# The depthwise stage's context and band loads on ScalarE's queue in place of SyncE's

## The diff under test

For the first three images the context loads and the band loads of the depthwise stage are issued by ScalarE's program in place of SyncE's. The first level's context and bands are issued at the start of the step, behind the wait for `mixed`; the bands of the second and third level are issued behind the wait for the convolution of the level before, ahead of that level's gelu. The wait for the banded matrices in DRAM moves to ScalarE too. SyncE keeps the gates' load and all loads of the last image. Sizes, buffers and the number of transfers stay.

```diff
+        def load_context(eng, b, u, q):
+            eng.dma_start(cin[0][u][:, :, CPAD:CPAD + W], group(ctxd, b, q)).then_inc(ctx_in[u], 16)
+        def load_band(eng, b, l, u, q):
+            eng.dma_start(band(b, l, u).rearrange("p n q -> p (n q)"),
+                          toep[l][ds(q, 1)].rearrange("k p c t -> p (k c t)")).then_inc(band_in[l][u], 16)
...
# SyncE
                 def depthwise_begin(b):
                     sp.dma_start(gates, gated[b].rearrange("l h w -> h l w")).then_inc(gates_in, 16)
-                    if b == 0:
-                        for l in range(3):
-                            sp.wait_ge(bands_out[l], 16 * H + 1)
                 def depthwise(b, i):
+                    if b < LAST:
+                        return
                     j = b * IT + i
                     for l in range(3):
                         yield (0, 4, 7)[l]
                         for u in range(2):
                             q = 2 * i + u
-                            if b < LAST and l == 0:
-                                sp.wait_ge(mixed[u], j + 1)
-                            else:
-                                sp.wait_ge(dw_p[u], 3 * j + l + (1 if b == LAST else 3))
+                            sp.wait_ge(dw_p[u], 3 * j + l + 1)
                             if l == 0:
-                                sp.dma_start(cin[0][u][:, :, CPAD:CPAD + W], group(ctxd, b, q))\
-                                    .then_inc(ctx_in[u], 16)
-                            sp.dma_start(band(b, l, u).rearrange("p n q -> p (n q)"),
-                                         toep[l][ds(q, 1)].rearrange("k p c t -> p (k c t)"))\
-                                .then_inc(band_in[l][u], 16)
+                                load_context(sp, b, u, q)
+                            load_band(sp, b, l, u, q)
...
# ScalarE
+                def depthwise_begin(b):
+                    if b == 0:
+                        for l in range(3):
+                            act.wait_ge(bands_out[l], 16 * H + 1)
                 def depthwise(b, i):
                     j = b * IT + i
+                    if b < LAST:
+                        yield 0
+                        for u in range(2):
+                            act.wait_ge(mixed[u], j + 1)
+                            load_context(act, b, u, 2 * i + u)
+                            load_band(act, b, 0, u, 2 * i + u)
                     for l in range(3):
                         yield 3 + 3 * l
                         for u in range(2):
                             act.wait_ge(dw_p[u], 3 * j + l + 4)
+                            if b < LAST and l < 2:
+                                load_band(act, b, l + 1, u, 2 * i + u)
                             if l == 0:
                                 act.wait_ge(mixed[u], j + 1)
```

More of the change, by code:

```diff
@@ L1064, in _ @@
                 act.sem_inc(right_entries, 2)
-                drive(act, meet, step, lambda: None, {"modulate": ln_and_exp, "close": ln_and_exp},
+                drive(act, meet, step, lambda: None, {"depthwise": depthwise_begin, "modulate": ln_and_exp, "close": ln_and_exp},
                       {"conv_norm": norm, "shift": shift, "conv_shift": lower_part, "table_norm": norm,
```

## The program it belongs to

```python
x = x + _L0_conv_ref(_gn(x), ...)   # 3x3 convolution, then a 64x64 product
x = x + _L1_conv_ref(_gn(x), ...)   # deformable: offsets, bilinear gather of 9 taps in 2 groups, depthwise, pointwise
x = x + _L2_conv_ref(_gn(x), ...)   # focal modulation, below
x = x + _L3_conv_ref(_gn(x), ...)   # triangle product of two gated projections

# in _L2_conv_ref
for l, k in enumerate((k0, k1, k2)):           # 3x3, 5x5, 7x7, one filter for each channel
    ctx = gelu(dwconv_same(ctx, k))
    ctx_all = ctx_all + ctx * gates[..., l:l + 1]
ctx_global = gelu(jnp.mean(ctx, axis=(1, 2), keepdims=True))
ctx_all = ctx_all + ctx_global * gates[..., FOCAL_LEVEL:]
```

## Baseline

| | |
|---|---|
| median of 3 runs | 12649.09 us (12644.57 to 16519.78) |
| profiled execution, its time | 12641.75 us |
| profiled execution, its span | 12640.0 us |
| granted TensorE clock, mean | 0.767 of full speed |
| TensorE busy | 7605.8 us (60%) |
| VectorE busy | 5176.5 us (41%) |
| ScalarE busy | 1779.0 us (14%) |
| GpSimd busy | 8672.8 us (69%), of it 8622.0 us in 9088 gathers |

### Profiler output for the unedited kernel

One profiled execution on the slowest core, in us unless ns is written; L12 is line 12 of the kernel. 1 busy time (PEld: TensorE's weight loads), 2 busy tenths in 40 slices (PEclk: granted clock), 3 DMA queues, 4 the chain that ended last, 5 costly groups with the idle time before them and its releaser, 6 DMA issues. The chain is left out here.

```text
span 12640.0 us, 137171 instructions
## 1 busy us (share of the span) xinstructions
PE 7605.8 (60%) x30934; PEld 5399.9 (43%) x30934; DVE 5176.5 (41%) x6121; ACT 1779.0 (14%) x2822; POOL 8672.8 (69%) x9172
## 2 busy tenths in 40 slices
PE   5666666665556575554455566555455567655488
PEld 3444444443345543433345444343334554343374
DVE  3443444433434353443443344344343435344333
ACT  1012111110001012110010011210000111211015
POOL 4777777777776577777776567777777657777700
PEclk8787878877777787776677787776677778777689
DMA  2333334333343323432234332342234332343272
GB/s 93 98 93 104 106 96 118 96 95 90 82 129 122 123 70 82 115 94 58 70 106 130 123 90 73 93 114 74 57 83 131 119 124 69 87 113 96 64 244 55
DMA packets 925614, 1257.38 MB, mean 99 GB/s; under 512 B 216152, under 2 KB 712216, under 8 KB 907096
## 3 DMA queue, kind: packets, MB, share of 16 engines
q0 software_dynamic: 290816, 596.17, 18.7%
q1 hardware_dynamic: 562984, 605.24, 15.0%
q10 hardware_dynamic: 71344, 51.39, 1.3%
HBM read 1069.42 MB, written 245.43 MB: 104 GB/s over the span
## 5 line engine op out<-in xcount | busy, mean ns | idle before, releaser
L564 POOL DMA_INDIRECT gathered<-table,idx x9088 | 8622.0, 949 | 3244.5 <-issue 3206.9
L1353 PE MATMUL acc<-stt,room 128*128 128x256 f32 (+2 forms) x15360 | 4100.6, 421 | 315.2 <-ACT stt L1054 315.2
L1353 PEld LDWEIGHTS acc<-stt,room 128*128 128x128 f32 (+1 forms) x15360 | 3121.7, 212 | 1223.7 <-issue 385.0
L1340 PE MATMUL pt<-mat,srow 128*128 128x128 f32 x2048 | 485.4, 381 | 3104.6 <-DVE srow L1736 3104.6
L1736 DVE TENSOR_REDUCE srow<-gathered 128x576 f32<-128x2304 f32 x512 | 2085.0, 4072 | 1.8
L1340 PEld LDWEIGHTS pt<-mat,srow 128*128 128x128 f32 x2048 | 317.9, 190 | 3356.4 <-DVE srow L1736 3320.1
L1705 DVE COPY idx<-idxn 128x18 uint32<-128x18 uint32 x512 | 98.3, 192 | 3202.9 <-DMA gathered<-table,idx 2786.9
L1729 DVE TENSOR_TENSOR gathered<-gathered,wtb 128x2304 f32<-128x2304 f32 x512 | 1305.4, 2550 | 62.1 <-DMA gathered<-table,idx 61.5
L1054 ACT ACTIVATE stt<-pt 128x1024 f32<-128x1024 f32 (+1 forms) x512 | 415.7, 812 | 6498.1 <-PE pt L1340 6481.9
L1209 PE MATMUL stage<-room 128*128 128x128 f32 x6784 | 866.8, 295 | 762.9 <-DMA room<-toep 759.9
L1209 PEld LDWEIGHTS stage<-room 128*128 128x128 f32 x6784 | 859.6, 211 | 782.7 <-issue 779.6
(11 more groups left out here) (213 smaller groups left out, 4249.0 us busy)
## 6 DMA issues: line engine op xcount, KB each, us to landing
gathered<-table SPq DMA_DIRECT2D x16384, 0.5 KB
gathered<-table,idx POOLq DMA_INDIRECT x9088
room<-toep SPq DMA_DIRECT2D x48, 1792.0 KB, 7.1
room<-toep SPq DMA_DIRECT2D x64, 1280.0 KB, 7.1
room<-toep SPq DMA_DIRECT2D x64, 768.0 KB, 6.5
table<-room SPq DMA_DIRECT2D x64, 512.0 KB, 3.1
toep<-in_taps SPq DMA_DIRECT2D x128, 224.0 KB
gathered<-toep SPq DMA_DIRECT2D x16, 1792.0 KB, 7.0
```

What stands on the lines that cost most here:

```text
L564: nc.gpsimd.indirect_dma_start(gat[r][:, k % K9 * G + k // K9, :], None, table[b].rearrange("(n e) -> n e", e=PAIR), bass.IndirectOffsetOn ...
L1340: ins = nc.tensor.transpose(pt[:, m, :], srow[r % 2][:, m * P:(m + 1) * P], M["ident"])
L1353: ins = nc.tensor.matmul(sums_of[:, pairs, :], wk[0:kk, m, dx, at:at + P], stt[0:kk, slots, m, dx:dx + W], start=start and m == 0 and dx == 0,
```

## Measured

Faster: a run takes 3.4% less time than it did.

The changed kernel takes 12215.97 us (median of 4 runs, 12192.18 to 12217.58), the kernel before 12646.83 us beside it: a ratio of 0.9656 (95% interval 0.9637 to 0.9675), so 431 us less. One run of the kernel before, of 16519.78 us, is left out of the ratio. The forecast of 12330 us had the direction and was 114 us short of the gain; its range ended at 12290 us.

A forecast was written before the change was run, and what follows sets the result against it. GpSimd's gathers set the step elsewhere (89.1 us), a loop of waits the depthwise steps (some 103 us). 24 steps x 14 us = 336 us, less some 20: 12649 - 316 = 12333 us; predicted 12330, between 12290 and 12430 us.

The forecast's parts named there:

- a loop of waits and not GpSimd set the depthwise step: Depthwise stages: pixels wait for depthwise and depthwise for pixels, a loop of some 103 us against GpSimd's 89.1 us elsewhere.
- pixels held up by the mix were a cost in themselves: SyncE's queue: pixel loads issue only after the previous step's mix; the change lets them start without it.
- the first of two holds: SyncE's 31 us wait for the mix before the context loads, with pixels behind it; 626 us over 42 times.
- the gain is in the waits and not in the queue: Depthwise loads: pixels start without the mix, bands follow their own convolution, within 89 us; no bytes change.
- a step loses about 14 us, and 24 steps 336: Each of 24 woven depthwise steps takes 103 to 104 us, not 89.1; 24 x 14 us = 336 us.
- 20 us would be left to lose: Some 20 us taken off the 336 us gain for depthwise steps that still catch on an arrival.
- The way to the other side, that ScalarE would hold its row copies behind the loads: ScalarE holds row copies behind mix and queue issue: 7 us more in 24 steps, about 12820 us; slower 0.04.

## Looking back

### Why the gain was forecast too small

**The main cause.** SyncE's program issued 128 single-pixel loads (51 us) and only then the second level's band loads, although the convolution that these had to wait for had ended some 34 us before (in one step at 3862.0 us, the bands' issue at 3896.3). TensorE, which runs its program in order, stood some 31 us in each depthwise step for those bands, 759.9 us in 25 waits. ScalarE's gelu and VectorE's mix came late by that, the row sums of the deformable step stood behind the mix in VectorE's program, and GpSimd, which waits for these sums and bounds the kernel elsewhere with its gathers, stood about 23 us a step. With the bands of the second and third level alone moved to ScalarE's queue the kernel took 12192.3 us against 12624.1, the whole gain, and TensorE's wait for bands fell to 11.2 us.

**That a loop of waits and not GpSimd set the depthwise step: right.** In the kernel before GpSimd made 71 gathers in 112 to 113 us; in the changed one two pixel fetches are 89.3 us apart, the time of 71 gathers.

**That pixels held up by the mix were a cost in themselves: only half right.** The forecast named SyncE's 31 us wait for the mix, ahead of the context loads, as the first of two holds. With that wait and those loads back on SyncE, and the later bands on ScalarE, nothing was lost (12192.3 us). With that wait taken away and the later bands left behind the pixels, 277 of some 430 us came back (12347.1 us, steps of 99.6 to 101.4 us), and TensorE still stood 569.4 us for bands. A loop can be cut at either place; cut at the mix it leaves a shorter loop, pixels to bands to the third level to row 3's sum to the next pixels, still above 89 us. Cut at the bands it leaves none that counts.

**That the gain is in the waits and not in the queue: right.** With the bands' bytes put on SyncE's queue a second time, unread, the changed kernel took 12198.4 us and a depthwise stage the same 726 us, with 241 GB/s moved in place of 155. With all loads on ScalarE's queue and only the two waits put back (SyncE's for the mix, and TensorE's for the pixels' issue ahead of the second level), it took 12392.5 us, some 200 us of the loss. The rest of the loss was not rebuilt by a run: the bands' landing 5.9 us after the pixels and GpSimd's gaps from 199 us into a stage on, where they began at 312 us with the waits alone, are read from the traces, and why the gaps began later there stays open.

The Trainium skill, page "DMA: Bandwidth & Descriptors", section "Anatomy of one DMA — SWDGE (gpsimd) path", says that a transfer engine never waits on a semaphore: the wait is done by the sequencer that issues, before it hands the transfer over. The traces agree for SyncE's queue: while it stood 31 us for the mix ahead of the context loads, nothing that came later in its program was issued, the pixels among it. The same page of the Trainium skill, section "Issuing engines are not separate DMA queues", says that transfers begun by several engines share the same 16 transfer engines, and that this saves only the issuing sequencer's time, "which is usually small relative to the DMA itself". The first half fits the landing of the largest band loads, which was no shorter on ScalarE's queue (10.0 us) than on SyncE's before (7.1 us). On the second the measurement differs here: the second level's bands stood behind 51 us of other issues in each step, landed 5.9 us after their own, and with the later bands on another queue the whole kernel was 432 us shorter.

**That a step loses about 14 us, and 24 steps 336: the step that failed.** The mechanism was right, and this term of the sum was too small. Its mean, a step of 103 us, came from windows that covered 710, 720 and 740 us of stages that last 916, 915 and 911. The first 199 us of a stage run at GpSimd's full rate and thin the mean; the last stretch, not in the windows, loses like the middle. A steady step took 112.5 us and so lost 112.5 - 89 = 23.5 us. Counted whole, the three stages held 613, 611 and 611 gathers; at 1.255 us each that is 147 + 148 + 144 = 439 us lost, not 336.

**That 20 us would be left to lose: right in size, by luck.** The forecast gave no working for it. The changed stages lose 7 us each, 21 in all. 439 - 21 = 418 us, against 431 measured; no run assigns the other 13.

**The way to the other side, that ScalarE would hold its row copies behind the loads: it did not.** TensorE's wait for these copies was 315.2 us over the run before and is 316.4 us now. A band load takes 0.35 to 0.54 us of ScalarE's queue.

### What to carry to other kernels

A queue's program is a chain too: a transfer that is ready but stands in the program behind 51 us of other issues is late by that much for whoever needs it, and no engine's busy share shows it. Look for an engine that is not the bottleneck standing once in each step for the same tile (here some 31 us, 25 times); give that load a place by its own dependence, on a queue with little before it, and move just that one.

To price a periodic loss, take one period in the steady state from the trace, and count the whole stage from border to border; a mean over a window that begins with a stretch of slack came out 14 us where the steady step lost 23.5.

### What was not expected of the hardware

The band loads landed no faster away from SyncE's queue: the 1792 KB loads took 10.0 us to land on ScalarE's queue and 7.1 on SyncE's before, and the kernel is faster all the same, as TensorE now stands only 11.1 us for bands. With the first level alone moved, these loads took 9.3 us on SyncE's queue too, so the longer landing is not shown to come from the queue. In the first depthwise stage the issue of 128 single-pixel loads took 50.7 to 51.1 us in the kernel before and 51.3 to 52.5 us in the changed one. The mean granted clock of TensorE in the depthwise stages was 0.76 to 0.77 of full speed before, with its idle stretches of some 31 us, 0.78 to 0.79 with the two waits put back alone, and is 0.82 in the changed kernel without them.
